# A new order of an iteration on TensorE, and the low parts of the middle signal's differences moved from GpSimd to VectorE

**Trace summary.** One profiled execution on the slowest core, in us unless ns is written; L12 is line 12 of the kernel. 1 busy time (PEld: TensorE's weight loads), 2 busy tenths in 40 slices (PEclk: granted clock), 3 DMA queues, 4 the chain that ended last, 5 costly groups with the idle time before them and its releaser, 6 DMA issues.

```text
span 1542.2 us, 29163 instructions
## 1 busy us (share of the span) xinstructions
PE 1448.2 (94%) x9235; PEld 1326.7 (86%) x9235; DVE 1107.2 (72%) x2291; ACT 877.4 (57%) x2070; POOL 839.6 (54%) x928
## 2 busy tenths in 40 slices
PE   6799999999999999999989999999999999999999
PEld 4688888888888888888779898998988989989888
DVE  7677667766676666666776877777778778777785
ACT  5465566566655666565555655555556556555552
POOL 4265556565655565655525655555556546555561
PEclk9899999999999999999999999999999999999999
DMA  6144423442343333433432332332433323323321
GB/s 148 42 113 110 110 84 83 114 111 78 88 110 97 82 95 109 109 108 89 139 101 83 81 109 60 103 105 59 109 87 76 109 70 93 108 56 109 96 67 69
DMA packets 56637, 145.16 MB, mean 94 GB/s; under 512 B 19365, under 2 KB 21861, under 8 KB 56586
## 3 DMA queue, kind: packets, MB, share of 16 engines
q1 hardware_dynamic: 55928, 144.19, 34.6%
q10 hardware_dynamic: 658, 0.30, 0.1%
HBM read 110.92 MB, written 33.55 MB: 94 GB/s over the span
## 4 chain that ended last, share of the span: by engine, by line
PE 41%; DVE 28%; issue 18%; POOL 10%; ACT 1%; DVEq 1%; DMA 0%; SPq 0%; POOLq 0%; ACTq 0%
PE bank L1651 17%; PE bank L1503 6%; PE bank L1505 6%; PE bank L1504 6%; DVE tw L1325 6%; DVE t_f L1322 5%; POOL d_l L408 4%; POOL d_f L404 3%; DVE tw L1329 3%; POOL o_l L409 2%; PE bank L1822 2%; DVE t_f L1317 2%; DVE w_l L1111 2%; DVE conv_buf L1348 2%; PE bank L1683 1%
## 5 line engine op out<-in xcount | busy, mean ns | idle before, releaser
L404 POOL TENSOR_TENSOR d_f<-sig 128x512 f32<-128x512 f32 x256 | 267.7, 1057 | 619.6 <-DVE sig L1311 412.6
L1651 PE MATMUL bank<-fw_h,ct_h 128*128 128x354 f32 (+2 forms) x1256 | 447.9, 357 | 2.1 <-DVE ct_l L1355 1.4
L1651 PE MATMUL bank<-fw_l,ct_h 128*128 128x354 f32 (+2 forms) x1256 | 445.5, 355 | 0.0
L1651 PE MATMUL bank<-fw_h,ct_l 128*128 128x354 f32 (+2 forms) x1256 | 441.8, 352 | 0.0
L408 POOL TENSOR_TENSOR d_l<-d_f,d_h 128x512 fp32r<-128x512 f32 x256 | 315.3, 1231 | 44.8 <-ACT d_h L669 44.5
L1651 PEld LDWEIGHTS bank<-fw_h,ct_l 128*128 128x128 f32 x1256 | 236.3, 188 | 22.3
L1651 PEld LDWEIGHTS bank<-fw_h,ct_h 128*128 128x128 f32 x1256 | 236.1, 188 | 18.4 <-issue 1.6
L1651 PEld LDWEIGHTS bank<-fw_l,ct_h 128*128 128x128 f32 x1256 | 238.2, 190 | 15.2
L409 POOL TENSOR_TENSOR o_l<-sig,o_h 128x256 fp32r<-128x256 f32 x256 | 220.0, 859 | 0.0
L754 ACT CAST ct_h<-bank 128x384 fp32r<-128x384 f32 x252 | 86.9, 375 | 176.0 <-PE bank L1822 68.7
L669 ACT CAST d_h<-d_f 128x512 fp32r<-128x512 f32 x256 | 158.7, 620 | 0.0
(11 more groups left out here) (256 smaller groups left out, 3288.4 us busy)
## 6 DMA issues: line engine op xcount, KB each, us to landing
xraw<-in_x_dram SPq DMA_DIRECT2D x32, 512.0 KB, 6.3
xres<-in_x_dram SPq DMA_DIRECT2D x32, 512.0 KB, 4.0
x_dram<-xout SPq DMA_DIRECT2D x32, 512.0 KB, 2.9
xraw<-x_dram SPq DMA_DIRECT2D x32, 512.0 KB, 6.4
xres<-x_dram SPq DMA_DIRECT2D x32, 512.0 KB, 4.4
xraw<-in_x_dram SPq DMA_DIRECT2D x32, 511.5 KB, 7.8
xraw<-x_dram SPq DMA_DIRECT2D x32, 511.5 KB, 7.8
out_dram<-xout SPq DMA_DIRECT2D x31, 512.0 KB, 2.9
```

The source lines that it names most:

```text
L404: return nc.gpsimd.tensor_tensor(d_f[h][:, :, :], m0, m1, ALU.subtract)
L1651: last = mm(ffn_ps[e][:, 0:cols.stop - cols.start], ctf((ct_h, ct_h, ct_l)[part], k), (fw_h, fw_l, fw_h)[part][:, k, cols], start=k == beg ...
```

**Starting point.**

- three runs: 1543.74, 1544.16, 1546.46 us; median 1544.16 us
- profiled execution: 1543.98 us, of it the span from first to last instruction 1542.2 us
- TensorE matmuls: busy 1448.2 us, 94% of the span, 9235 instructions
- VectorE, ScalarE, GpSimd: busy 72%, 57%, 54%
- mean granted TensorE clock: 0.993
- HBM: 94 GB/s over the span

**Computes.**

```python
out = x
for i, typ in enumerate(('same', 'upsample', 'same', 'downsample')):
    # s = style @ mw.T + mb; weight = SCALE * w * s; weight *= rsqrt(sum(weight**2) + EPS)
    out = _layer(out, style, weights[i], biases[i], mod_w[i], mod_b[i], typ)
# layer 0: x = x + einsum('bsd,ed->bse', out, identity)
# layer 1: x = x + out @ W_base.T + b_base + 2 * sum_e gate_e * (out @ A_e.T) @ B_e.T
#          gate = softmax over 4 chosen experts of router_W @ out + router_b + log(prior)
```

**Change tried.** Nothing of what is computed changes. The diff does this:

- **Order on TensorE.** `stage_mix` stands right behind `stage_v`, and `stage_turn` at the end of the iteration, directly before the next `stage_v`. Layer 0: v, mix, ffn 3, u, ffn 33, conv, ffn 12, turn. Layer 1: v, mix, ffn 4, u, ffn 50, conv, `turn_z`, ffn 18, ranks, turn; the last pair of layer 1 keeps the turn inside the product.
- **First convolution.** The sums of both halves go into one bank (`comp_ps[1]`) ahead of the cross terms of half 0 and half 1, and are released together. The cross terms of half h wait for `ct_ready` of half h of the pair before in the loops, and for both halves in unrolled iterations.
- **Turned result.** `turned_high` and `turned_low` take a half of 512 columns in one instruction instead of 384 and 128; `ffn_result` of the pair before stands ahead of `turned_low`.
- **Middle signal.** `d_l` is made on VectorE inside `t_low`, between the low part of the taps and its copy to the other partitions; GpSimd keeps `o_l`. The first signal's `d_l` stays on GpSimd. GpSimd's `differ` of the next pair waits for `t_ready`, since VectorE now reads `d_f`.
- **Order on ScalarE and VectorE.** `f_high` comes ahead of `y_high(0)`, and the high taps of a half directly behind that half's `y_high`; `gate_exp` follows `x_take`; the scaled weights of the next pair and the preparation stand ahead of `sum_scaled(0)`. On VectorE the preparation moves from before `f_low` to behind `t_low`, and `w2_low` from between the two `conv_out` to ahead of them.

```diff
-        m_ps = [b[:, 0:QL] for b in comp_ps]
+        m_ps = [comp_ps[1][:, h * QL:(h + 1) * QL] for h in range(2)]
...
-                def mixed(j):
+                def mixed(j, alone=False):
                     for h in range(2):
                         pool.wait_ge(s["y_made"], 2 * j + h + 1)
                         differ(h).then_inc(s["d_made"], 1)
                     for h in range(2):
                         pool.wait_ge(s["x_hi"], halves(j, h, True))
-                        lows(h).then_inc(s["x_ready"], 1)
+                        if alone:
+                            low_d(h)
+                        low_o(h).then_inc(s["x_ready"], 1)
...
+                        if before is not None:
+                            pool.wait_ge(before["s"]["t_ready"], 2 * (j if before is ly else NPAIR) - 1 + h)
                         pool.wait_ge(s["x_scaled"], 2 * j + h + 1)
                         differ(h).then_inc(s["d_made"], 1)
...
                     mix_scaled(j, 0)
                     mix_scaled(j, 1)
+                    f_high(j)
                     y_high(j, 0)
-                    f_high(j)
+                    t_high(j, 0)
                     y_high(j, 1)
-                    t_high(j)
+                    t_high(j, 1)
+                    t_sides(j)
...
                         v.tensor_tensor(tw[h][:, 1, :, 0, :], t_f[h][:, :, :], tw[h][:, 0, :, 0, :].bitcast(F32),
                                         ALU.subtract).then_inc(s["t_lo"], 1)
+                        if not alone:
+                            dve.wait_ge(s["x_hi"], halves(j, h, True))
+                            v.tensor_tensor(d_l[h][:, :, 1:QL + 1], d_f[h][:, :, :], d_h[h][:, :, 1:QL + 1].bitcast(F32), ALU.subtract)
...
                     mix_out(j, 0)
                     mix_out(j, 1)
+                    f_low(j)
+                    t_low(j)
                     if step is not None:
                         prep_behind_v(step)
-                    f_low(j)
-                    t_low(j)
...
                     def sums():
-                        if not h:
-                            pe.wait_ge(s["v_ready"], 2 * j + 2)
-                        three(m_ps[h], *w[2], o_h[h][:, mid], o_l[h][:, mid], True, True).then_inc(s["p_acc"], 1)
+                        for h in range(2):
+                            pe.wait_ge(s["x_ready"], halves(j, h))
+                            last = three(m_ps[h], *w[2], o_h[h][:, mid], o_l[h][:, mid], not h, True)
+                        last.then_inc(s["p_acc"], 2)
+
+                    def crosses(h):
+                        pe.wait_ge(s["x_ready"], halves(j, h))
+                        if not first:
+                            pe.wait_ge(s["ct_ready"], 4 * j if type(j) is int else 4 * j + 2 * h - 2)
...
                 def body(j, step=None):
                     stage_v(j)
-                    ffn(ly, j - 1, 0, 9)
-                    stage_mix(j, 0)
-                    stage_mix(j, 1)
-                    ffn(ly, j - 1, 9, 12)
+                    stage_mix(j)
+                    ffn(ly, j - 1, 0, 3)
                     stage_u(j)
-                    ffn(ly, j - 1, 12, 33)
+                    ffn(ly, j - 1, 3, 36)
                     stage_conv(j, 0)
                     stage_conv(j, 1)
-                    ffn(ly, j - 1, 33, 39)
+                    ffn(ly, j - 1, 36, 48)
                     stage_turn(j)
-                    ffn(ly, j - 1, 39, 48)
...
+                    stage_mix(j)
+                    ffn(ly, j - 1, 0, 4)
                     if not composed:
                         stage_u(j)
-                    ffn(ly, j - 1, 17, 49)
+                    ffn(ly, j - 1, 4, 54)
                     stage_conv(j, 0)
                     stage_conv(j, 1)
                     turn_z(j - 1)
...
+                    else:
+                        ffn(ly, j - 1, 54, 72)
+                        ffn_ranks(j - 1)
+                        stage_turn(j)
```

More of the change, by code:

```diff
@@ L440, in edges, with body @@
                     put_edge(j, 1)
-                def body(j, last=False):
-                    mixed(j)
+                def body(j, last=False, alone=False):
+                    mixed(j, alone)
                     pool.wait_ge(s["ct_acc"], 2 * j)
@@ L494, in _ @@
                     split_low(1)
-                with pool.Fori(1, NPAIR - 1) as j:
+                body(1, alone=ly["lora"])
+                with pool.Fori(2, NPAIR - 1) as j:
                     body(j)
@@ L743, in sum_scaled, with turned_high @@
                                          bias=beta[:, bass.ds(2 * j + h, 1)]).then_inc(s["p_scaled"], 1)
[L745 to L755, removed]
+                def turned_high(j, last=False):
+                    if last and ly["lora"]:
+                        for part, ks in enumerate((slice(0, 6), slice(6, 8))):
+                            for h in range(2):
+                                if part:
+                                    act.wait_ge(s["ffn_acc"], len(BLOCKS[True]) * j)
+                                    act.wait_ge(s["ct_ready"], 4 * j + h + 1)
+                                else:
+                                    act.wait_ge(s["ct_acc"], 2 * j + h + 1)
+                                nc.scalar.copy(ct_h[:, ks, h, :], conv_ps[h][:, :].rearrange("p (k o) -> p k o", o=C)[:, ks, :]
+                                               ).then_inc(s["ct_hi"], 1)
+                        return
+                    for h in range(2):
+                        act.wait_ge(s["ct_acc"], 2 * j + h + 1)
+                        nc.scalar.copy(ct_h[:, :, h, :],
+                                       conv_ps[h][:, :].rearrange("p (k o) -> p k o", o=C)).then_inc(s["ct_hi"], 2)
                 def opening_high(part):
@@ L844, in body @@
                         w2_high(layers[1], 0)
+                    elif not composed and not last:
+                        w2_high(ly, j + 1)
+                    if step is not None:
+                        prep(step)
                     sum_scaled(j, 0)
-                    if not composed and not last:
-                        w2_high(ly, j + 1)
                     x_next(j, 0, last)
                     sum_scaled(j, 1)
-                    if step is not None:
-                        prep(step)
                     x_next(j, 1, last)
@@ L1454, in _ @@
                     fw_low(14, 16)
-                    for part in range(2):
-                        turned_low(0, part)
-                    t_low(1)
+                    turned_low(0)
+                    t_low(1, True)
                 def body(j, step=None, composed=False, last=False, v_done=False):
@@ L1473, in body @@
                         w2_low(ly, j + 1)
+                    conv_out(j, 0)
                     conv_out(j, 1)
-                    turned_low(j, 0)
-                    for e in range(len(BLOCKS[ly["lora"]])):
-                        ffn_result(ly, j - 1, e)
-                    turned_low(j, 1)
+                    if not (last and ly["lora"]):
+                        for e in range(len(BLOCKS[ly["lora"]])):
+                            ffn_result(ly, j - 1, e)
+                    turned_low(j, last)
                 body(1, None, n == 1, False, n == 0)
@@ L1645, in ffn @@
                         if not e:
-                            pe.wait_ge(s["ct_ready"], 4 * j + 2)
+                            pe.wait_ge(s["ct_ready"], 4 * j + (2 if opens else 4))
                         pe.wait_ge(s["ffn_out"], block_outs(ly, j, e))
-                    if k == late and not e and not part:
+                    if opens and not k and not e and not part:
                         pe.wait_ge(s["ct_ready"], 4 * j + 4)
@@ L1794, in stage_mix @@
                         sums()
-                    three(conv_ps[h][:, 0:QL], *w[0], d_h[h][:, 0, mid], d_l[h][:, 0, mid], True, True)
-                    three(conv_ps[h][:, QL:2 * QL], *w[1], d_h[h][:, 1, mid], d_l[h][:, 1, mid], False, True).then_inc(s["conv_acc"], 1)
+                    crosses(0)
+                    crosses(1)
                     if late:
```

117 lines of the change are left out of this document (64 added, 53 removed).

**After the run.** The kernel now needs 5.4% less time.

The changed kernel takes 1462.02 us (median of three executions; 1460.0 to 1464.22), the kernel before beside it 1545.01 us: ratio 0.946, interval 0.944 to 0.948. A fourth execution of the changed kernel took 4904.85 us, cause unknown, and is left out; with it the median would be 1463.12. Forecast was 1469 (1459 to 1488), so the sign, the size and the range held.

What follows compares the result with a forecast made beforehand. TensorE, 94% busy, was taken as the bound, by matmul pace and its waits. Gains of 55.7 (layer 1), 11.4 (unrolled), 5.0 (layer 0 loop) and 3.4 (pairs 31 and 1), 75.5 us, took 1543.98 to 1469 us, range 1459 to 1488.

Steps and rivals of the forecast that it cites:

- Layer 1, 29 x 1.92 = 55.7: Layer 1, pairs 2 to 30: convolution, gates and result stalls go, 1.92 us per iteration, 55.7 us in all.
- Taps and gates: Longer matmul stretches hide both chains: taps 1.4 us to spare at the worst, layer 1's gates 1.2 us.
- Rival 3: Taps stay late through the two-input lock, 2.4 us extra; convolution waits 0.5 in all 60 pairs: 1499 us; chance 0.07.
- The narrowest place: Layer 1's first cross terms: turned result lets TensorE start at 2.2 us, it arrives at 2.33, 0.13 to spare.
- Rival 1: Turned result 0.3 us later, cross terms 0.2 late plus 0.1 refill: 1482 us; chance 0.17 shared with an exposed jump.
- Loop jump: Jump between the short transposes and v: bounds 0 and 0.3 us for 38 jumps, 0 taken.
- Unrolled pairs: Layer 0's 20 unrolled pairs: stalls of 22.0 us, less 20 x 0.43 new wait, less 2 for preparation: gain 11.4.
- The loop of layer 0: Convolution's wait and refill go, 9 x 0.56 = 5.0 us; iteration 20.58 instead of 21.14 us.
- Opening and pair 1: No gain put on the opening; layer 0's pair 1 swaps waits of 2.5 us for one of 0.43: gain 2.0.
- Layer change: Layer 0's pair 31 loses turn wait 0.86 and convolution wait 0.49: gain 1.35; layer 1's opening 0, bounds -2 and +2.
- rival 5: Moving `d_l` to VectorE does nothing by itself, order alone gives the gain; same time, chance inside the forecast's 0.70.
- Rival 4: First signal becomes the bound: lateness paid in each of 60 iterations, 1589 us at 2 us late; chance 0.03.

Runs made afterwards that it cites:

- experiment 9: Changed kernel with the cross terms ahead of the sums in the first convolution, in every pair but the first: 1537.69 us, ratio 0.9967 to the kernel before.
- experiment 6: Changed kernel with unrolled pairs from 2 on waiting for the turned result one half at a time, as the loops do: 1455.74 us, ratio 0.9430.
- experiment 7: As experiment 6, with pair 15's logarithm of the preparation behind `mix_scaled` on ScalarE instead of ahead of it: 1452.47 us, ratio 0.9404.
- experiment 8: Changed kernel with VectorE's third bias step of the opening put back behind the ends' second step: 1465.91 us, ratio 0.9494.
- Experiment 2: Kernel before, old order, with only the middle signal's `d_l` moved to VectorE: 1518.05 us, ratio 0.9827.
- experiment 4: Changed kernel with the old 21 and 32 matmuls ahead of the convolution and the middle signal's `d_l` on GpSimd: 1545.28 us, ratio 1.000.
- experiment 3: Changed kernel with the old 21 and 32 matmuls ahead of the convolution, `d_l` kept on VectorE: 1517.53 us, ratio 0.9821.

**Why the prediction held, and what in it did not.**

- **Layer 1, 29 x 1.92 = 55.7: right.** Measured 56.7; the period is 21.68 where 21.72 was forecast. The way to it was to add up the matmuls' own distances and to charge each stall with its refill.
- **Taps and gates: right, with slack.** Half 0's taps were forecast 5.2 us behind u's result (11.1 - 5.95) and came 4.7 behind it (1106.38, u's last matmul ended at 1101.64); `zcat` was forecast by 16.9 against 18.1 and has 2.3 us to spare instead of 1.2. The walk had charged more of GpSimd's work than VectorE met. Its own terms add up to less and to more than it says: 10.1 and one `o_l` of 0.8 are 10.9, not 11.1, and all 2.3 us of GpSimd's work make 12.4, not 12, which leaves 1.0 us to spare at the worst and not 1.4. Rival 3 needs 2.8 us more than 11.1 for its wait of 0.5, not 2.4. None of this changes the sum.
- **The narrowest place: right.** 0.13 forecast, 0.18 measured (experiment 9). Rival 1 didn't happen, but a chain longer by 0.2 us would have made it true.
- **Loop jump: nothing**, the value taken. The Trainium skill ("Advanced Engine Details and Errata", Control Flow Timing) gives 51 to 108 ns for a branch; in this trace v starts 0.80 behind the first of eight transposes in the loops, and the periods leave no room for it, so if it takes this long it is hidden. The upper bound of 0.3 had no row behind it.
- **Unrolled pairs: the term was mis-sized, in three ways.** The new wait costs 0.59 and not 0.43, but in ten pairs and not twenty: 5.9 us against 8.6 (experiment 6 gives back 5.9 in them). The allowance of 2 us for preparation is about what pair 15 costs, though not for the reason given: it was the logarithm's table loads ahead of `mix_scaled`, not the first signal (experiment 7). And the stalls removed are larger: 16.1 + 5.9 + 2.0 (pair 15, experiment 7) = 24.0 us, against 22.0. Most of this is pair 9, which took 24.19 us before. The prediction's rule gives 20.58 + 1.96 + 0.25 = 22.79; it left out that the granted clock was 0.83 in the 10 us from 260, where the wait is.
- **The loop of layer 0:** 20.48 and not 20.58, so 6.1 and not 5.0. The wait was charged at 0.56; without it the period falls by 0.66.
- **Opening and pair 1: both terms wrong, in opposite ways.** The opening was put at 0 and gave 4.75 us ahead of v(1), because `beta` now comes ahead of 3.5 us of preparation on VectorE (experiment 8). Pair 1 was put at 2.0 and gave 0.4 (21.67 to 21.29): its convolution still waits 1.05 for `tw`.
- **The end:** 0 forecast, +0.7 measured. 0.6 of it is the new wait in the last pair of layer 1, which the sum had only for layer 0 (experiment 6 takes away 0.8).
- **Layer change: sign wrong.** -1.35 forecast, +1.4 measured. The transposes of pair 31 lost their wait, but two others came, each close behind transposes, as PE's timeline of after shows:

```profile
721.75 0.49 PE L1684 MATMUL bank<-fw_h,ct_h 128*128 128x512 f32 x1 [0.65 <-DVE ct_l L1389]
...
773.71 0.36 PE L1536 MATMUL bank<-d_h,w_h 128*128 128x256 f32 x1 [1.06 <-DVE ct_l L1389]
```

  The first lies in the stretch from v(0) to v(1) of layer 1, which is 1.2 us longer than before (24.70, 23.49); pair 31 gained 1.1 and not 1.35. The rest is the clock. From v(1) to v(2) it takes 48.18 us in after and 46.96 before, but 47.05 in experiment 8, which has the second wait as well. Windows of 10 us of after and of experiment 8:

```profile
750.00:760.00 10.00, 7.71 (x41) 0.83 0.30 105
```
```profile
750.00:760.00 10.00, 8.59 (x50) 1.00 0.45 160
```

  Matmul by matmul the two run alike up to 756 us and from 760 on, and in between after falls behind by 1.2 us. Why the clock fell there in most kernels with the new order and not in this one stays open.
- **`d_l` (rival 5): right with the new order, wrong with the old.** The sentence that on VectorE, with the old cover, it would put the convolution 0.1 to 1 us later added its 0.7 and left out what it takes away: GpSimd's instruction that stretched VectorE's. Experiment 2 shows a gain of 26 us. The forecast of the whole did not rest on this sentence. The Trainium skill ("SBUF — State Buffer", Who interferes with whom) has the rule by which this could have been forecast, and the prediction cites it, since both of GpSimd's subtractions read SBUF and VectorE's low taps have two inputs there; the traces agree (1.50 to 1.62 while GpSimd works, 0.63 alone).
- **Rival 3 was a matter of cover, not of the lock alone.** With the old cover and `d_l` on GpSimd (experiment 4) nothing is left of the gain. The prediction took the taps as the ones in danger; the runs show that in layer 1 the gates behind them are.
- **Rival 4 (the first signal):** no wait for `o_l` in any loop. How much slack it has was not measured.

**What to carry to other kernels.**

Find each chain that leads from a result of TensorE over the other engines back to an input of TensorE. Put more matmuls between the two than the chain lasts, with all of the neighbour's work in its way. Reordering then gains what all its stalls cost, drains and refills too. Moving an operation to an already busier engine can shorten that chain, if on the old engine it blocked the other one; whether it does depends on how much cover there is, so try the two edits apart and together. When the big piece of work that can wait is moved, list all that it had been covering, the rare steps as well (here a logarithm and the layer change), and not only the chain for which it is moved.

**What the runs showed of the hardware.**

- A subtraction that GpSimd makes in 1.31 us lengthened VectorE's work beside it by more than VectorE needs to make it itself (0.68): 2.71 us without `d_l` on VectorE, 2.05 with it. The smallest operations suffer as much as large ones: the gates' last, 128x32, took 0.19, or 1.19 beside a subtraction of GpSimd (experiment 3).
- A stall of TensorE cost 0.19 to 0.33 us more than its idle time: an idle 1.83 cost 2.02 (pair 15, 23.39 to 21.37), 0.35 cost 0.59 (unrolled pairs), and 0.33, the mean of layer 0's loop before, cost 0.66 (21.14 to 20.48).
- A stall can cost clock as well: behind the same wait in pair 15 the granted clock stayed at 2.4 GHz in after and fell to 1.2 GHz for a time in experiment 6, which cost another 1.56 us (23.39, 24.95).
- In the opening the granted clock was 0.77 in 10 us full of matmuls, behind 10 us with 3.05 us of them; behind 10 us with 6.22 it was 1.00.
